# Recurrence of the last state-space attention: decays in PSUM, units of 1024 elements in two halves of the feature tiles

## Chip, cores and metric

One core of one Trainium2 chip. The metric is the device time of one execution in microseconds (us), the median of three runs. TensorE (PE) does the matmuls, VectorE (DVE) and ScalarE (ACT) and GpSimd (POOL) work on rows of 128 partitions, SyncE (SP) issues the transfers. SBUF is the working memory; PSUM has 8 banks of 512 float32 per partition and takes the results of the matmuls. GpSimd works on SBUF alone in this kernel.

## What is computed

A decoder of 4 layers (attention, cross attention, feed-forward, each followed by a residual sum and a layer norm) on x of 16 sequences x 128 tokens x 256 features. The change lies in the attention of the last layer, a Mamba block: 512 inner features, 16 states per feature.

```
x_in, z = split(x @ in_proj_w);  x_in = silu(conv(x_in) + conv_b)
delta_in, Bp, Cp = split(x_in @ x_proj_w)
delta = softplus(delta_in @ dt_proj_w + dt_proj_b);  A = -exp(A_log)
step t:  h = exp(dt * A) * h + dt * bt * xt          # h: 512 features x 16 states
         y = sum over states (h * ct) + D * xt
out = (y * silu(z)) @ out_proj_w
```

## The kernel before

The 16 sequences are worked in 4 groups of 4 sequences. A group holds T = 4 x 128 = 512 tokens in the free dimension, and `l3_attn` (its engine programs are at L1975 to L2191) runs once for each group. Its 512 inner features are DT_ = 4 feature tiles of 128 partitions. So one state of one group is 128 partitions x 2048 elements (4 tiles x 512 tokens), and the recurrence over time is a scan along the free dimension, one for each of the STATES = 16 states, with zeros put into the decays at each sequence's first token.

For one state s (a unit of 2048 elements) the work passes through all engines:

- TensorE, `spread_out(s)` (L2041 to L2051): row s of B and row s of C are spread over all partitions by a bf16 matmul each (L2049), into bank 4 + s % 2 (B) and bank 6 + s % 2 (C).
- ScalarE (L2101): the decays exp(dt * a), four activations of 512 elements into SBUF; then (L2104) a copy of the C row from PSUM into `c_row`.
- VectorE: the drive, `dtu` times the B row read from PSUM (L2153); a memset of the 16 first tokens in the decays (L2157); the scan (L2162), whose two inputs, decay and drive, both lie in SBUF.
- GpSimd (L2186): state times the C row, 2048 elements, into `out`.
- TensorE, `add_up(s)` (L2035 to L2040): four float32 matmuls with the identity add `out` to banks 0 to 3, one bank for each feature tile, over the 16 states. A float32 matmul shows as two MATMUL records.

decay, drive, state and out are double-buffered in one SBUF tile, `room` (`l_attn_room` in the trace). Each engine works through its own instruction list in order and waits on semaphores. The order on TensorE is written out by hand:

```
spread_out(0)
spread_out(1)
for s in range(STATES):
    if s + 2 < STATES:
        spread_out(s + 2)
    add_up(s)
```

`spread_out(s)` waits for the drive and the C copy of state s - 2, `add_up(s)` for `out` of state s. On ScalarE the decays of state s wait for the scan and for the GpSimd product of state s - 2. After the 16 states VectorE waits until all are summed and does the gate, for each feature tile u * d + bank (L2168) and times silu(z) (L2170); then TensorE projects to the tokens (L167) and `Finish` does the layer norm.

Of the kernel before, what the change touches and what calls it, by code (L numbers as in the profile page):

```python
# [9 lines left out]
ALU = mybir.AluOpType  # L10
# [3 lines left out]
P = 128  # L14
NB = 4
# [1956 lines left out]
def l3_attn(net, prefetch):  # L1972
# [6 lines left out]
    with ExitStack() as sub:  # L1979
# [18 lines left out]
            for k in range(6))  # L1998
        ring = [room[:, k * DT_ * T:(k + 1) * DT_ * T].rearrange("p (m t) -> p m t", m=DT_)
                for k in range(8)]  # L2000
        Y = (4, 5, 6, 7)
        decay, drive, state, out = ring[0:2], ring[2:4], ring[4:6], ring[6:8]
        (zeros_ready, in_in_psum, in_taken, conv_ready, u_ready,
         x_in_psum, delta_ready, bc_ready, dt_in_psum, positive_ready, exp_ready, log_ready, dt_ready, a_ready, b_in_psum, c_in_psum, drive_ready,
         c_ready, decay_ready, state_ready, out_ready, summed, yz_ready, y_ready,
         dve_steps, act_steps) = net.signals(30)[4:]
        finish = Finish(net, net.signals(4), banks=(2, 3))
        with nc.Block() as block:
# [5 lines left out]
            def _(pe):  # L2014
# [20 lines left out]
                def add_up(s):  # L2035
                    pe.wait_ge(out_ready, s + 1)
                    for m in range(DT_):
                        mm = pe.matmul(net.banks[m][:], net.ident[:], out[s % 2][:, m, :],  # L2038
                                       start=s == 0, stop=s == STATES - 1)
                    mm.then_inc(summed, 1)  # L2040

                def spread_out(s):


                    if s >= 2:
                        pe.wait_ge(drive_ready, s - 1)
                        pe.wait_ge(c_ready, s - 1)
                    for bank, col, done in ((4, s, b_in_psum), (6, STATES + s, c_in_psum)):
                        pe.matmul(net.banks[bank + s % 2][:],  # L2049
                                  pick[:, col:col + 1].broadcast_to([PARTS, P]),  # L2050
                                  bc[:], start=True, stop=True).then_inc(done, 1)  # L2051

                spread_out(0)
                spread_out(1)
                for s in range(STATES):
                    if s + 2 < STATES:
                        spread_out(s + 2)
                    add_up(s)
# [6 lines left out]
            def _(act):  # L2065
# [30 lines left out]
                for s in range(STATES):  # L2096
                    if s >= 2:
                        act.wait_ge(state_ready, s - 1)
                        act.wait_ge(out_ready, s - 1)
                    for m in range(DT_):  # L2100
                        nc.scalar.activation(decay[s % 2][:, m, :], dt[:, m, :], ACT.Exp,  # L2101
                                             scale=a[:, m * STATES + s:m * STATES + s + 1]).then_inc(decay_ready, 1)
                    act.wait_ge(c_in_psum, s + 1)
                    nc.scalar.copy(c_row[s % 2][:], net.banks[6 + s % 2][:]).then_inc(c_ready, 1)  # L2104
# [3 lines left out]
            def _(dve):  # L2108
# [40 lines left out]
                for s in range(STATES):  # L2149
                    dve.wait_ge(b_in_psum, s + 1)  # L2150
                    if s >= 2:
                        dve.wait_ge(state_ready, s - 1)
                    tt(drive[s % 2], dtu[:],  # L2153
                       net.banks[4 + s % 2][:].unsqueeze(1).broadcast_to([P, DT_, T]),
                       ALU.mult).then_inc(drive_ready, 1)
                    dve.wait_ge(decay_ready, DT_ * (s + 1))
                    chain(nc.vector.memset(decay[s % 2].rearrange("p m (b t) -> p (m b) t", b=NB)[:, :, 0],  # L2157
                                           0.0))
                    dve.wait_ge(drive_ready, s + 1)
                    if s >= 2:  # L2160
                        dve.wait_ge(out_ready, s - 1)
                    nc.vector.tensor_tensor_scan(state[s % 2].rearrange("p m t -> p (m t)"),  # L2162
                                                 decay[s % 2].rearrange("p m t -> p (m t)"),
                                                 drive[s % 2].rearrange("p m t -> p (m t)"),
                                                 0.0, ALU.mult, ALU.add).then_inc(state_ready, 1)
                dve.wait_ge(summed, STATES)
                for m in range(DT_):
                    chain(stt(out=u[:, m, :], in0=u[:, m, :], scalar=w["d"][:, m:m + 1],  # L2168
                              in1=net.banks[m][:], op0=ALU.mult, op1=ALU.add))
                    tt(dtu[:, m, :], u[:, m, :], zs[:, m, :], ALU.mult).then_inc(yz_ready, 1)  # L2170
# [7 lines left out]
            @block.gpsimd  # L2178
            def _(pool):
                nc.gpsimd.memset(padded, 0.0).then_inc(zeros_ready, 1)  # L2180
                for s in range(STATES):
                    pool.wait_ge(state_ready, s + 1)
                    pool.wait_ge(c_ready, s + 1)
                    if s >= 2:
                        pool.wait_ge(summed, s - 1)
                    nc.gpsimd.tensor_tensor(out[s % 2], state[s % 2],  # L2186
                                            c_row[s % 2][:].unsqueeze(1).broadcast_to([P, DT_, T]),
                                            ALU.mult).then_inc(out_ready, 1)
# [565 lines left out]
```

## Time and profile before

| | us |
|---|---|
| median of 3 runs | 3968.24 (3954.43 to 3971.59) |
| the profiled execution | 3968.99 |
| its span, first to last instruction | 3967.0 |
| first drive of a group to its projection, first group | 156.64 |
| the same, each of the three other groups | 155.63 |

The span is 2.0 us shorter than the time of its execution, which stands 0.8 us above the median. The two rows on the groups are read from the starts of instructions: the group's first L2153 and the first L167 after the gate. In the trace a row of the timeline gives start, duration, engine, line, operation, output<-inputs, how many are merged, and in brackets the idle time before it with what ended it. Matmul records are pipelined: their starts are measured, their ends are modelled and overlap the next one.

### The profile page before, as it was taken

What the parts mean: (1) busy time and instruction counts of PE and PEld (TensorE: products, weight loads), DVE (VectorE), ACT (ScalarE), POOL (GpSimd) and SP (SyncE); (2) the same over time, 40 slices, a digit from 0 to 9 for tenths busy, and PEclk for the clock granted to TensorE, in tenths of its full rate; (3) what the DMA queues carried; (4) which work ended last, traced back from release to release, by engine and by line L of the source; (5) the groups of instructions that cost most, each with busy time, mean ns of one, the idle gap of its engine ahead of it and who ended that gap; (6) DMA issues with size and microseconds to landing.
All of it is one profiled execution on the core that took longest, in us unless ns stands there. A gap on an engine that the chain in (4) does not pass through costs nothing. (4 is left out here: it accounts for less than half of the span.)

```text
span 3967.0 us, 36524 instructions
## 1 busy us (share of the span) xinstructions
PE 2621.9 (66%) x14174; PEld 1662.1 (42%) x14174; DVE 1886.1 (48%) x2927; ACT 933.6 (24%) x1455; POOL 618.0 (16%) x365
## 2 busy tenths in 40 slices
PE   3887657674926750299467778755666667567887
PEld 2554434444825640288235555622322323234443
DVE  1453323431233358400653342349678595974454
ACT  1223222220102122022223221123232332322222
POOL 0000000003030012100100002114224051331221
PEclk7998878877966655699678879877788888777988
DMA  9000010004630000254100012600000000000000
GB/s 313 1 8 13 1 43 1 1 9 163 219 95 19 1 2 0 111 195 150 38 16 1 1 44 94 209 27 0 0 0 0 0 0 0 0 24 11 1 1 22
DMA packets 93434, 182.04 MB, mean 46 GB/s; under 512 B 8144, under 2 KB 79056, under 8 KB 87376
## 3 DMA queue, kind: packets, MB, share of 16 engines
q1 hardware_dynamic: 85584, 158.74, 11.8%
q0 software_dynamic: 7680, 20.98, 1.7%
q8 instruction: 113, 1.85, 0.2%
q14 instruction: 57, 0.47, 0.0%
HBM read 124.12 MB, written 55.57 MB: 45 GB/s over the span
## 5 line engine op out<-in xcount | busy, mean ns | idle before, releaser
L2038 PE MATMUL bank<-l_attn_room,identity 128*128 128x512 f32 x512 | 345.2, 837 | 219.4 <-POOL l_attn_room L2186 219.4
L2162 DVE TENSOR_TENSOR_SCAN l_attn_room<-l_attn_room 128x2048 f32<-128x2048 f32 x64 | 413.8, 6466 | 3.4
L2186 POOL TENSOR_TENSOR l_attn_room<-l_attn_room,l_attn_c_on_all_rows 128x2048 f32<-128x2048 f32 x64 | 288.6, 4510 | 543.7 <-DVE l_attn_room L2162 543.7
L158 PE MATMUL bank<-x_features,weights 128*128 128x512 f32 x608 | 303.8, 657 | 64.7 <-PEq L121 52.6
L2038 PEld LDWEIGHTS bank<-l_attn_room,identity 128*128 128x128 f32 x512 | 132.0, 270 | 413.0 <-POOL l_attn_room L2186 256.4
L2101 ACT ACTIVATE l_attn_room<-l_attn_step,l_attn_minus_exp_a_log 128x512 f32<-128x512 f32 x256 | 163.7, 710 | 352.5 <-POOL l_attn_room L2186 335.2
L158 PEld LDWEIGHTS bank<-x_features,weights 128*128 128x128 f32 x608 | 127.4, 212 | 224.7 <-issue 216.4
L335 DVE TENSOR_REDUCE negmax_slots<-bank 128x16 f32<-128x2048 f32 x48 | 110.1, 2293 | 192.3 <-PE bank L270 192.3
L2305 PE MATMUL bank<-l_ffn_hidden_parts,l_ffn_sign_weights 128*128 128x512 bf16 x768 | 166.4, 379 | 0.0
L149 PE MATMUL bank<-identity,x_tokens 128*128 128x128 f32 x288 | 62.2, 373 | 149.9 <-DVE x_tokens L197 147.8
L208 ACT ACTIVATE ln_rstd<-ln_inverse_var 128x4 f32<-128x4 f32 x48 | 9.9, 205 | 607.5 <-DVE ln_inverse_var L194 583.8
L158 PE MATMUL bank<-l_ffn_tile_xT,l_ffn_tile_weights 128*128 128x256 f32 x664 | 151.2, 383 | 1.0 <-issue 0.6
L167 PE MATMUL bank<-l_ffn_tile_weights,l_ffn_hidden 128*128 128x256 f32 x664 | 149.3, 379 | 0.0
L2153 DVE TENSOR_TENSOR l_attn_room<-l_attn_step_times_input,bank 128x2048 f32<-128x2048 f32 x64 | 144.5, 2258 | 0.1
L167 PE MATMUL bank<-weights,x_features 128*128 128x256 f32 (+2 forms) x448 | 127.7, 442 | 13.9 <-PEq L121 10.2
L158 PEld LDWEIGHTS bank<-l_ffn_tile_xT,l_ffn_tile_weights 128*128 128x128 f32 x664 | 127.2, 192 | 19.4 <-issue 1.3
L167 PEld LDWEIGHTS bank<-l_ffn_tile_weights,l_ffn_hidden 128*128 128x128 f32 x664 | 123.5, 190 | 15.4
L149 PEld LDWEIGHTS bank<-identity,x_tokens 128*128 128x128 f32 x288 | 44.9, 187 | 168.7 <-DVE x_tokens L197 110.7
L167 PEld LDWEIGHTS bank<-weights,x_features 128*128 128x128 f32 x448 | 95.3, 249 | 47.2 <-issue 34.2
L2305 PEld LDWEIGHTS bank<-l_ffn_hidden_parts,l_ffn_sign_weights 128*128 128x128 bf16 x768 | 75.2, 98 | 90.6
L892 POOL DMA_INDIRECT l_ffn_tile_weights<-expert_slots,l_ffn_slot_number x48 | 46.3, 964 | 388.0 <-DMA expert_slots<-l_ffn_tile_y 374.0
L1397 PE MATMUL bank<-identity,l_xattn_numerator 128*128 128x128 f32 x32 | 7.9, 428 | 144.6 <-DVE l_xattn_numerator L1454 144.6
(496 smaller groups left out, 4634.4 us busy)
## 6 DMA issues: line engine op xcount, KB each, us to landing
l_ffn_tile_weights<-l_ffn_experts SPq DMA_DIRECT2D x15, 2180.0 KB, 8.9
ffn_experts_tile_weights<-l_ffn_experts_experts SPq DMA_DIRECT2D x23, 1024.0 KB, 5.6
expert_slots<-zeros SPq DMA_DIRECT2D x8, 2048.0 KB, 17.0
l_ffn_tile_weights<-l_ffn_experts SPq DMA_DIRECT2D x23, 512.0 KB, 4.4
l_ffn_tile_x<-expert_slots SPq DMA_DIRECT2D x38, 256.0 KB, 2.8
expert_slots<-l_ffn_tile_y SPq DMA_DIRECT2D x38, 256.0 KB, 5.0
expert_slots<-zeros SPq DMA_DIRECT2D x1, 5888.0 KB, 29.3
l_ffn_experts_tile_x<-expert_slots SPq DMA_DIRECT2D x23, 256.0 KB, 2.7
```

Of the source, the lines that this page charges most:

```text
L149: mm = pe.transpose(net.banks[banks[f]][:, seq(b)], src[:, b, f * P:(f + 1) * P], net.ident[:])
L158: mm = pe.matmul(out, w[:, f, m * P:(m + 1) * P], src[:, f, :], start=start and f == 0, stop=stop and f == k - 1)
L167: mm = pe.matmul(out, srcT[:, f, seq(b)], w[:, f, :], start=start and f == 0, stop=stop and f == k - 1)
L208: nc.scalar.activation(net.rstd[:], net.rvar[:], ACT.Sqrt).then_inc(self.rstd_ready, 1)
L335: nc.vector.reduce_max(net.negmax[b % 2][:, :, SHIFT_ROW].rearrange("p (t r) -> p r t", t=4), self.scores.rearrange("p r (t k) -> p r t k" ...
L892: nc.gpsimd.indirect_dma_start(self.rows[k][:, b, :], None, net.slots_dram, bass.IndirectOffsetOnAxis(ap=self.slot_no[k][:, b:b + 1], axis ...
L2038: mm = pe.matmul(net.banks[m][:], net.ident[:], out[s % 2][:, m, :], start=s == 0, stop=s == STATES - 1)
L2101: nc.scalar.activation(decay[s % 2][:, m, :], dt[:, m, :], ACT.Exp, scale=a[:, m * STATES + s:m * STATES + s + 1]).then_inc(decay_ready, 1)
L2153: tt(drive[s % 2], dtu[:], net.banks[4 + s % 2][:].unsqueeze(1).broadcast_to([P, DT_, T]), ALU.mult).then_inc(drive_ready, 1)
L2162: nc.vector.tensor_tensor_scan(state[s % 2].rearrange("p m t -> p (m t)"), decay[s % 2].rearrange("p m t -> p (m t)"), drive[s % 2].rearra ...
L2186: nc.gpsimd.tensor_tensor(out[s % 2], state[s % 2], c_row[s % 2][:].unsqueeze(1).broadcast_to([P, DT_, T]), ALU.mult).then_inc(out_ready, 1)
L2305: mm = pe.matmul(net.banks[bank[8 + m]][:], w1[:, k, m * P:(m + 1) * P], part[:, k, :], start=k == 0 and i == 0, stop=k == 7 and i == 2)
```

## The change

The unit becomes half a state: 2 feature tiles, 1024 elements, and there are UNITS = 32, first the 16 states of tiles 0 and 1, then the 16 states of tiles 2 and 3. The decays go to PSUM (banks 2 and 3, or 4 and 5, by turns). The B row has one bank (6) and the C row one bank (7), where each had two. `spread_out` is issued one unit ahead and not two. On ScalarE the wait for the GpSimd product moves from ahead of the decays to ahead of the C copy. The gate is a function: tiles 0 and 1 are gated behind the scan of unit 17, and `add_up(16)`, which starts the sums in banks 0 and 1 anew, waits for them (`y_taken`); tiles 2 and 3 are gated at the end.

```diff
@@ -1996,14 +1996,15 @@
         conv, delta, ex, one_ex, lost, positive = (
             room[:, at + k * DT_ * T:at + (k + 1) * DT_ * T].rearrange("p (m t) -> p m t", m=DT_)
             for k in range(6))
-        ring = [room[:, k * DT_ * T:(k + 1) * DT_ * T].rearrange("p (m t) -> p m t", m=DT_)
-                for k in range(8)]
+        ring = [room[:, k * 2 * T:(k + 1) * 2 * T].rearrange("p (m t) -> p m t", m=2) for k in range(6)]
         Y = (4, 5, 6, 7)
-        decay, drive, state, out = ring[0:2], ring[2:4], ring[4:6], ring[6:8]
+        drive, state, out = ring[0:2], ring[2:4], ring[4:6]
+        decay, B_ROW, C_ROW = [net.psum[:, 2:4, :], net.psum[:, 4:6, :]], 6, 7
+        UNITS = 2 * STATES
         (zeros_ready, in_in_psum, in_taken, conv_ready, u_ready,
          x_in_psum, delta_ready, bc_ready, dt_in_psum, positive_ready, exp_ready, log_ready, dt_ready, a_ready, b_in_psum, c_in_psum, drive_ready,
-         c_ready, decay_ready, state_ready, out_ready, summed, yz_ready, y_ready,
-         dve_steps, act_steps) = net.signals(30)[4:]
+         c_ready, decay_ready, state_ready, out_ready, summed, yz_ready, y_ready, y_taken,
+         dve_steps, act_steps) = net.signals(31)[4:]
         finish = Finish(net, net.signals(4), banks=(2, 3))
         with nc.Block() as block:
             @block.sync
@@ -2032,30 +2033,30 @@
                 pe.wait_ge(positive_ready, DT_)
                 pe.wait_ge(exp_ready, DT_)
 
-                def add_up(s):
-                    pe.wait_ge(out_ready, s + 1)
-                    for m in range(DT_):
-                        mm = pe.matmul(net.banks[m][:], net.ident[:], out[s % 2][:, m, :],
+                def add_up(n):
+                    s = n % STATES
+                    pe.wait_ge(out_ready, n + 1)
+                    if n == STATES:
+                        pe.wait_ge(y_taken, 2)
+                    for j in range(2):
+                        mm = pe.matmul(net.banks[j][:], net.ident[:], out[n % 2][:, j, :],
                                        start=s == 0, stop=s == STATES - 1)
                     mm.then_inc(summed, 1)
 
-                def spread_out(s):
-
-
-                    if s >= 2:
-                        pe.wait_ge(drive_ready, s - 1)
-                        pe.wait_ge(c_ready, s - 1)
-                    for bank, col, done in ((4, s, b_in_psum), (6, STATES + s, c_in_psum)):
-                        pe.matmul(net.banks[bank + s % 2][:],
-                                  pick[:, col:col + 1].broadcast_to([PARTS, P]),
+                def spread_out(n):
+                    s = n % STATES
+                    if n:
+                        pe.wait_ge(drive_ready, n)
+                        pe.wait_ge(c_ready, n)
+                    for bank, col, done in ((B_ROW, s, b_in_psum), (C_ROW, STATES + s, c_in_psum)):
+                        pe.matmul(net.banks[bank][:], pick[:, col:col + 1].broadcast_to([PARTS, P]),
                                   bc[:], start=True, stop=True).then_inc(done, 1)
 
                 spread_out(0)
-                spread_out(1)
-                for s in range(STATES):
-                    if s + 2 < STATES:
-                        spread_out(s + 2)
-                    add_up(s)
+                for n in range(UNITS):
+                    if n + 1 < UNITS:
+                        spread_out(n + 1)
+                    add_up(n)
                 pe.wait_ge(yz_ready, DT_)
                 for b in range(NB):
                     project_tokens(pe, net.banks[Y[b]][:, 0:D], dtu, b, w_out).then_inc(y_ready, 1)
@@ -2093,15 +2094,18 @@
                 load_table(net, ACT.Exp)
                 act.wait_ge(dt_ready, 1)
                 act.wait_ge(a_ready, 1)
-                for s in range(STATES):
-                    if s >= 2:
-                        act.wait_ge(state_ready, s - 1)
-                        act.wait_ge(out_ready, s - 1)
-                    for m in range(DT_):
-                        nc.scalar.activation(decay[s % 2][:, m, :], dt[:, m, :], ACT.Exp,
+                for n in range(UNITS):
+                    s, half_ = n % STATES, n // STATES
+                    if n >= 2:
+                        act.wait_ge(state_ready, n - 1)
+                    for j in range(2):
+                        m = 2 * half_ + j
+                        nc.scalar.activation(decay[n % 2][:, j, :], dt[:, m, :], ACT.Exp,
                                              scale=a[:, m * STATES + s:m * STATES + s + 1]).then_inc(decay_ready, 1)
-                    act.wait_ge(c_in_psum, s + 1)
-                    nc.scalar.copy(c_row[s % 2][:], net.banks[6 + s % 2][:]).then_inc(c_ready, 1)
+                    act.wait_ge(c_in_psum, n + 1)
+                    if n >= 2:
+                        act.wait_ge(out_ready, n - 1)
+                    nc.scalar.copy(c_row[n % 2][:], net.banks[C_ROW][:]).then_inc(c_ready, 1)
                 finish.run_act(act)
 
             @block.vector
@@ -2146,28 +2150,35 @@
                 chain(tt(dt[:], dt[:], lost, ALU.subtract))
                 nc.vector.engine_nop().then_inc(dt_ready, 1)
                 chain(tt(dtu[:], dt[:], u[:], ALU.mult))
-                for s in range(STATES):
-                    dve.wait_ge(b_in_psum, s + 1)
-                    if s >= 2:
-                        dve.wait_ge(state_ready, s - 1)
-                    tt(drive[s % 2], dtu[:],
-                       net.banks[4 + s % 2][:].unsqueeze(1).broadcast_to([P, DT_, T]),
+                def gate(half_):
+                    dve.wait_ge(summed, STATES * (half_ + 1))
+                    for j in range(2):
+                        m = 2 * half_ + j
+                        stt(out=u[:, m, :], in0=u[:, m, :], scalar=w["d"][:, m:m + 1], in1=net.banks[j][:],
+                            op0=ALU.mult, op1=ALU.add).then_inc(y_taken, 1)
+                        dve.wait_ge(y_taken, m + 1)
+                        tt(dtu[:, m, :], u[:, m, :], zs[:, m, :], ALU.mult).then_inc(yz_ready, 1)
+
+                for n in range(UNITS):
+                    half_ = n // STATES
+                    dve.wait_ge(b_in_psum, n + 1)
+                    if n >= 2:
+                        dve.wait_ge(state_ready, n - 1)
+                    tt(drive[n % 2], dtu[:, 2 * half_:2 * half_ + 2, :],
+                       net.banks[B_ROW][:].unsqueeze(1).broadcast_to([P, 2, T]),
                        ALU.mult).then_inc(drive_ready, 1)
-                    dve.wait_ge(decay_ready, DT_ * (s + 1))
-                    chain(nc.vector.memset(decay[s % 2].rearrange("p m (b t) -> p (m b) t", b=NB)[:, :, 0],
-                                           0.0))
-                    dve.wait_ge(drive_ready, s + 1)
-                    if s >= 2:
-                        dve.wait_ge(out_ready, s - 1)
-                    nc.vector.tensor_tensor_scan(state[s % 2].rearrange("p m t -> p (m t)"),
-                                                 decay[s % 2].rearrange("p m t -> p (m t)"),
-                                                 drive[s % 2].rearrange("p m t -> p (m t)"),
+                    dve.wait_ge(decay_ready, 2 * (n + 1))
+                    chain(nc.vector.memset(decay[n % 2].rearrange("p m (b t) -> p (m b) t", b=NB)[:, :, 0], 0.0))
+                    dve.wait_ge(drive_ready, n + 1)
+                    if n >= 2:
+                        dve.wait_ge(out_ready, n - 1)
+                    nc.vector.tensor_tensor_scan(state[n % 2].rearrange("p m t -> p (m t)"),
+                                                 decay[n % 2].rearrange("p m t -> p (m t)"),
+                                                 drive[n % 2].rearrange("p m t -> p (m t)"),
                                                  0.0, ALU.mult, ALU.add).then_inc(state_ready, 1)
-                dve.wait_ge(summed, STATES)
-                for m in range(DT_):
-                    chain(stt(out=u[:, m, :], in0=u[:, m, :], scalar=w["d"][:, m:m + 1],
-                              in1=net.banks[m][:], op0=ALU.mult, op1=ALU.add))
-                    tt(dtu[:, m, :], u[:, m, :], zs[:, m, :], ALU.mult).then_inc(yz_ready, 1)
+                    if n == STATES + 1:
+                        gate(0)
+                gate(1)
 
                 def add(b):
                     dve.wait_ge(y_ready, b + 1)
@@ -2178,13 +2189,13 @@
             @block.gpsimd
             def _(pool):
                 nc.gpsimd.memset(padded, 0.0).then_inc(zeros_ready, 1)
-                for s in range(STATES):
-                    pool.wait_ge(state_ready, s + 1)
-                    pool.wait_ge(c_ready, s + 1)
-                    if s >= 2:
-                        pool.wait_ge(summed, s - 1)
-                    nc.gpsimd.tensor_tensor(out[s % 2], state[s % 2],
-                                            c_row[s % 2][:].unsqueeze(1).broadcast_to([P, DT_, T]),
+                for n in range(UNITS):
+                    pool.wait_ge(state_ready, n + 1)
+                    pool.wait_ge(c_ready, n + 1)
+                    if n >= 2:
+                        pool.wait_ge(summed, n - 1)
+                    nc.gpsimd.tensor_tensor(out[n % 2], state[n % 2],
+                                            c_row[n % 2][:].unsqueeze(1).broadcast_to([P, 2, T]),
                                             ALU.mult).then_inc(out_ready, 1)
     net.end_sublayer()
```

## Rows read from the trace of the kernel before

**Rows 1.** The page: the costliest groups; columns busy us, mean ns, idle before.

```profile
L2038 PE MATMUL bank<-l_attn_room,identity 128*128 128x512 f32 x512 | 345.2, 837 | 219.4 <-POOL l_attn_room L2186 219.4
L2162 DVE TENSOR_TENSOR_SCAN l_attn_room<-l_attn_room 128x2048 f32<-128x2048 f32 x64 | 413.8, 6466 | 3.4
L2186 POOL TENSOR_TENSOR l_attn_room<-l_attn_room,l_attn_c_on_all_rows 128x2048 f32<-128x2048 f32 x64 | 288.6, 4510 | 543.7 <-DVE l_attn_room L2162 543.7
...
L2101 ACT ACTIVATE l_attn_room<-l_attn_step,l_attn_minus_exp_a_log 128x512 f32<-128x512 f32 x256 | 163.7, 710 | 352.5 <-POOL l_attn_room L2186 335.2
...
L2153 DVE TENSOR_TENSOR l_attn_room<-l_attn_step_times_input,bank 128x2048 f32<-128x2048 f32 x64 | 144.5, 2258 | 0.1
```

**Rows 2.** The timeline, start of the first group, VectorE and GpSimd.

```profile
2680.92 2.29 DVE L2148 TENSOR_TENSOR l_attn_step_times_input<-l_attn_step,l_attn_conv_silu 128x2048 f32<-128x2048 f32 x1
...
2683.25 2.29 DVE L2153 TENSOR_TENSOR l_attn_room<-l_attn_step_times_input,bank 128x2048 f32<-128x2048 f32 x1
...
2685.64 4.42 DVE L2162 TENSOR_TENSOR_SCAN l_attn_room<-l_attn_room 128x2048 f32<-128x2048 f32 x1
...
2690.15 4.50 POOL L2186 TENSOR_TENSOR l_attn_room<-l_attn_room,l_attn_c_on_all_rows 128x2048 f32<-128x2048 f32 x1 [69.56 <-DVE l_attn_room L2162]
...
2692.34 6.59 DVE L2162 TENSOR_TENSOR_SCAN l_attn_room<-l_attn_room 128x2048 f32<-128x2048 f32 x1
```

**Rows 3.** The timeline, one state in the middle of the group, all engines.

```profile
2765.69 6.73 PE L2038 MATMUL bank<-l_attn_room,identity 128*128 128x512 f32 x8 [3.04 <-POOL l_attn_room L2186]
...
2769.84 2.26 DVE L2153 TENSOR_TENSOR l_attn_room<-l_attn_step_times_input,bank 128x2048 f32<-128x2048 f32 x1
2769.99 4.52 POOL L2186 TENSOR_TENSOR l_attn_room<-l_attn_room,l_attn_c_on_all_rows 128x2048 f32<-128x2048 f32 x1 [4.36 <-DVE l_attn_room L2162]
...
2772.18 6.61 DVE L2162 TENSOR_TENSOR_SCAN l_attn_room<-l_attn_room 128x2048 f32<-128x2048 f32 x1
2772.25 0.60 PE L2049 MATMUL bank<-l_attn_b_and_c_parts,l_attn_pick_row 96*128 96x512 bf16 x2
...
2774.56 3.70 PE L2038 MATMUL bank<-l_attn_room,identity 128*128 128x512 f32 x8 [1.71 <-POOL l_attn_room L2186]
...
2778.10 0.60 PE L2049 MATMUL bank<-l_attn_b_and_c_parts,l_attn_pick_row 96*128 96x512 bf16 x2
...
2778.71 2.26 DVE L2153 TENSOR_TENSOR l_attn_room<-l_attn_step_times_input,bank 128x2048 f32<-128x2048 f32 x1
```

**Rows 4.** The rows of L2049: duration ns min/median/max.

```profile
L2049 PE MATMUL bank<-l_attn_b_and_c_parts,l_attn_pick_row x128: 376/380/634, 2672.9 to 3514.6; 96*128 96x512 bf16 x128
```

**Rows 5.** Shorter operations of the same kinds, elsewhere: groups by shape.

```profile
L1472 POOL TENSOR_TENSOR l_xattn_exp_k_v<-l_xattn_exp_k,ctx_features 128x512 f32<-128x512 f32 x8 | 9.3, 1180 | 3.2 <-ACT l_xattn_exp_k L1408 3.2
L976 DVE TENSOR_TENSOR_SCAN l_ffn_cumulated<-not_first_block,l_ffn_slots 128x128 f32<-128x128 f32 x2 | 0.8, 424 | 0.1
```

**Rows 6.** The timeline, end of the first group.

```profile
2816.53 6.60 DVE L2162 TENSOR_TENSOR_SCAN l_attn_room<-l_attn_room 128x2048 f32<-128x2048 f32 x1
...
2827.77 6.41 PE L2038 MATMUL bank<-l_attn_room,identity 128*128 128x512 f32 x8 [3.46 <-POOL l_attn_room L2186]
...
2834.21 0.75 DVE L2168 SCALAR_TENSOR_TENSOR l_attn_conv_silu<-l_attn_conv_silu,weights,bank 128x512 f32<-128x512 f32 x1 [11.08 <-PE bank L2038]
...
2839.89 8.94 PE L167 MATMUL bank<-weights,l_attn_step_times_input 128*128 128x256 f32 x32 [5.72 <-DVE l_attn_step_times_input L2170]
```

**Rows 7.** Windows: length; busy PE, PEld, DVE, ACT, POOL; granted clock; DMA.

```profile
2683.25:2839.89 156.64, 97.51 (x156) 37.31 (x156) 144.51 (x56) 47.53 (x79) 72.16 (x16) 0.73 0.00 0
```

**Rows 8.** Windows of 1 us inside the recurrence, the same columns.

```profile
2764.00:2765.00 1.00, 0.00 (x0) 0.00 (x0) 1.00 (x1) 0.00 (x0) 1.00 (x1) 0.99 0.00 0
2765.00:2766.00 1.00, 0.31 (x1) 0.32 (x2) 1.00 (x1) 0.27 (x1) 0.63 (x1) 0.50 0.00 0
...
2770.00:2771.00 1.00, 1.00 (x3) 0.37 (x2) 1.00 (x1) 0.00 (x0) 1.00 (x1) 0.50 0.00 0
...
2772.00:2773.00 1.00, 0.85 (x3) 0.10 (x1) 0.95 (x3) 0.00 (x0) 1.00 (x1) 1.00 0.00 0
```

## The prediction, written before the changed kernel was run

> **What bounds the kernel now.** I read the costliest groups of the page first, then the timeline of one state, then short windows for the clock. The scan is the largest VectorE item and has almost no idle time before it: 64 scans, 413.8 us, 3.4 us idle, while ScalarE and GpSimd wait 335 and 544 us [rows 1]. So VectorE sets the pace: drive to drive 8.87 us for a state [rows 3]. What another engine does beside it costs nothing.
>
> Two things stand out. The first scan of a group takes 4.42 us, the second 6.59 us at the same shape [rows 2]. GpSimd's product starts at 2690.15 and ends at 2694.65; the scan beside it starts at 2692.34 and ends at 2698.93, which is 4.28 us behind the product's end. The scan does its work once the product is out of the way. 4 scans at 4.42 and 60 at 6.60 make the 413.8 us; the stretching is 60 x 2.18 = 131 us. Yet the drive, one input in SBUF and one in PSUM, starts 0.15 us ahead of the product, and neither is longer for it: 2.26 us and 4.52 us [rows 3], against 2.29 us for a product of two SBUF inputs without GpSimd, and 4.50 us [rows 2].
>
> **The change, part by part.**
>
> *Scan.* With the decays in PSUM a scan has one SBUF input, as the drive has. I take the stretching as gone. From 0.424 us at 128 elements [rows 5] and 4.42 us at 2048 [rows 2] a scan of 1024 takes 0.42 + 896 x 2.08 ns = 2.29 us. No row shows a scan from PSUM. The nearest row, the drive, says no dearer; the far end is twice as long, 4.58 us. I take 2.29.
>
> *Drive and memset.* Drive start to scan start is 2772.18 - 2769.84 = 2.34 us [rows 3]. Half the elements: at least 1.17, at most 2.34; most of it goes by the element (2.26 us for 2048, nearly half of the scan's 2.08 ns each), so 1.27 with a fixed part of 0.2. The unit is then 1.27 + 2.29 - 0.08 (the next drive starts that much ahead of the scan's end) = 3.48 us of VectorE. 32 of them are 111.4 us, against 2823.13 - 2683.25 = 139.9 us now, from the first drive to the end of the last scan [rows 2, 6]. That is the gain that the change offers: 28 us a group.
>
> The Trainium skill speaks against it ("VectorE: DVE Perf Modes", the section on the TRN2 errata): 58 fixed cycles for an SBUF source, 120 for a PSUM source, 62 cycles or an estimated 0.065 us more for a scan. By that, 60 scans on the path would give 4 us back. The drive's rows (2.26 from PSUM, 2.29 from SBUF) don't show it, and the sum leaves it out.
>
> *GpSimd.* Between 1.18 us at 512 [rows 5] and 4.51 at 2048 [rows 1]: 2.29 us for 1024. It has 4.36 us idle a state now; two products a unit pair are 4.58 of about 8.2.
>
> *ScalarE.* The same number of decays, and 16 more copies of a C row for a group. Even at the 0.71 us of a decay they are 45 us in all, hidden by the 335 us in which the decays wait [rows 1]. The decays of unit n + 2 can start with the end of scan n and are wanted 4 us or more later: cost nothing. The C copy's wait on the product of n - 2 is met by then.
>
> *TensorE, and the new wait.* B has one bank, and `spread_out` is one unit ahead. TensorE's list runs: sums of n, B and C rows of n + 2. Its sums of n wait for the product of n, and behind them stands the B row that the drive of n + 2 waits for. So a loop closes over two units:
>
> scan 2.29; to the product's start 0.09 [rows 2]; product 2.29; to the sums 0.05 [rows 3]; two sums, half of 2778.10 - 2774.56 [rows 3], 1.77; the B row's matmul 0.38 [rows 4]; to VectorE 0.03 [rows 6]; drive to scan 1.27. Together **8.17 us for two units**, 4.08 each, above VectorE's 3.48. Before, a B row was ready a whole state early. VectorE will idle about 0.6 us ahead of each drive.
>
> This holds with TensorE at 2.4 GHz. The same eight records take 6.56 us from start to start at the lower clock (2765.69 to 2772.25) [rows 3], so sums 3.28 and B row 0.63 [rows 4]: **9.93 us**, 4.97 each. Today the clock costs nothing, since VectorE does not wait for TensorE; now TensorE is in the loop. After an idle stretch the granted clock falls to 0.50, it comes back to 1.00 after a stretch of work [rows 8], and over the first group it is 0.73 [rows 7]: between two levels, 1.00 and 0.50, that is 54% of the time low. With the change TensorE works about 2.2 us of each 4.1, so its gaps are about 2 us, where two of them in a row are 3.0 and 1.7 now [rows 3], before the low clock and before the full one. I expect the low clock for a quarter of the time, which is the middle between none and 0.54, rounded down for the shorter gaps. 15 double units then take 15 x (8.17 + 0.25 x 1.76) = 129.2 us; the first two units 7.0.
>
> *The gate of tiles 0 and 1.* It leaves the end and goes behind scan 17, where it holds TensorE's `add_up(16)` until the second bank is read. The whole gate is 2839.89 - 2834.21 = 5.68 us for eight operations [rows 6], 0.71 each, so half is 2.84, and the bank is read one operation before: 2.13. Then 1.77 + 0.38 and two handovers, 0.08, to drive 18, so 4.4 us behind scan 17, where the loop alone has 0.5. Cost 3.9 us, at the low clock (TensorE has been idle about 5 us) 5.6; I take 4.7.
>
> *The end.* Now from the last scan's end, 2823.13, to the projection, 2839.89: 16.8 us [rows 6]. Then: 0.09 + product 2.29 + 0.05 + four records 2.0 to 3.4 + 0.03 + half the gate 2.84 = 7.3 to 8.7; I take 8.3.
>
> **Sum.** A group: 7.0 + 129.2 + 4.7 + 8.3 = 149.2 us, against 156.64 once and 155.63 three times. Four groups: 597 against 623.5, 27 us less. Nothing outside this stretch changes. 3968.99 - 27 = 3942 for an execution like the profiled one; the median stands 0.8 lower, so **3941 us**. Most of the 112 us (28 a group) that VectorE is spared go into waits for the B row.
>
> **The rivals.** 0.5% (20 us) is about what a measurement of this kernel can tell from no change.
>
> *VectorE keeps the pace.* If product, sums or handovers are together 1.2 us shorter than priced, the loop is under VectorE's 2 x 3.48 and hides. 111.4 + 2.8 + 7.3 = 121.5 a group, 137 us less: 3831. For it: the idle of ScalarE and GpSimd. Against: all terms of the loop have rows. Chance 0.10.
>
> *TensorE stays at the low clock.* 7.0 + 15 x 9.93 + 5.6 + 8.7 = 170.3 a group, 58 us more: **4026, slower**. The place is the two sums and the B row in the loop. It decides from 47% on, where a double unit reaches 9.0 us and the group its present 155.9. For it: half of the first group is at that clock today [rows 7]. Against: at the low clock TensorE works 4.1 us of 5.0, which brings it back. Chance 0.08.
>
> *The scan still waits for the product*, or is longer from PSUM. If it waits: 0.09 + 2.29 + 2.29 = 4.67 us a unit, 3.5 + 31 x 4.67 + 4.7 + 8.3 = 161.3, 22 us more: 3990. Against: the drive beside the product. The Trainium skill ("SBUF — State Buffer", Who interferes with whom) says that a VectorE instruction with at most one SBUF input does not contend with GpSimd, so by it this rival is out. The trace agrees for the drive (2.26 us) and has no such scan. At twice the length, VectorE alone would take 5.8 us a unit, some 170 us more, which I give hardly any weight. Chance 0.16, of that 0.03 within 0.5%.
>
> *My forecast*, a loop through TensorE with the clock between: with no low clock 7.0 + 122.6 + 3.9 + 7.3 = 140.8, so 3908; at 0.54 of low clock 7.0 + 136.8 + 5.6 + 8.7 = 158.1, so 3977. Chance 0.66, split 0.44 and 0.22 at 3948.
>
> **The numbers.** Faster 0.44 + 0.10 = 0.54; same 0.22 + 0.03 = 0.25; slower 0.08 + 0.13 = 0.21. The range leaves out the VectorE case and the low clock and takes in my forecast and the waiting scan: 3895 to 3995.
>
> **What would show it.** Scans of 1024 at 2.29 us throughout, not 3.4 or more. VectorE idle ahead of the drives, released by TensorE, about 0.6 us for 30 units a group (4 groups x 30 x 0.8 = some 100 us in all with the low clock); none of it would mean the VectorE case. Starts of every second drive 8.2 us apart at granted clock 1.00 and 9.9 at 0.50. A hole of 4 to 6 us ahead of drive 18. Last scan to projection 7 to 9 us. I am wrong in mechanism if VectorE has no such idle time, or if it is released by ScalarE or GpSimd.

## The result and the profile after

The changed kernel takes 3989.88 us (median of 4 runs, 3985.09 to 3992.79), against 3968.05 for the kernel before (3954.43 to 3971.59). The ratio is 1.006, interval 1.0041 to 1.008: slower by 0.6%, where 3941 us and "faster" were forecast. In three more rounds of both on another occasion (c1, below) it was 3983.28 against 3967.54, ratio 1.0052, interval 1.0021 to 1.0082. Single executions of one kernel lie 20 us and more apart, so ratios count here, not single times. The profiled execution took 3992.79 us, its span is 3990.8.

The costliest groups on the page of the changed kernel, to be held against [rows 1]; the columns are busy us, mean ns, idle before:

```profile
L2042 PE MATMUL bank<-l_attn_room,identity 128*128 128x512 f32 x512 | 329.1, 777 | 245.9 <-POOL l_attn_room L2197 214.3
L2197 POOL TENSOR_TENSOR l_attn_room<-l_attn_room,l_attn_c_on_all_rows 128x1024 f32<-128x1024 f32 x128 | 300.3, 2346 | 581.4 <-DVE l_attn_room L2175 581.4
...
L2175 DVE TENSOR_TENSOR_SCAN l_attn_room<-bank,l_attn_room 128x1024 f32<-128x1024 f32 x128 | 293.1, 2290 | 5.1 <-DVE bank L2171 0.7
...
L2167 DVE TENSOR_TENSOR l_attn_room<-l_attn_step_times_input,bank 128x1024 f32<-128x1024 f32 x128 | 154.6, 1208 | 148.7 <-PE bank L2052 148.6
```

The change did what it is built to do: all 128 scans take 2.29 us, 293 us of VectorE in place of 414. What it gained there is in the last column of the last row. The drives, which waited for nothing before (0.1 us), now wait 148.6 us for TensorE's B row (L2052). VectorE is no longer what sets the pace.

The timeline shows where. The same kernel, two units and the drives of the next two:

```profile
2703.31 1.22 DVE L2167 TENSOR_TENSOR l_attn_room<-l_attn_step_times_input,bank 128x1024 f32<-128x1024 f32 x1 [1.21 <-PE bank L2052]
...
2704.64 2.29 DVE L2175 TENSOR_TENSOR_SCAN l_attn_room<-bank,l_attn_room 128x1024 f32<-128x1024 f32 x1
...
2706.85 1.20 DVE L2167 TENSOR_TENSOR l_attn_room<-l_attn_step_times_input,bank 128x1024 f32<-128x1024 f32 x1
2707.01 2.35 POOL L2197 TENSOR_TENSOR l_attn_room<-l_attn_room,l_attn_c_on_all_rows 128x1024 f32<-128x1024 f32 x1 [2.48 <-DVE l_attn_room L2175]
...
2709.41 2.92 PE L2042 MATMUL bank<-l_attn_room,identity 128*128 128x512 f32 x4 [2.42 <-POOL l_attn_room L2197]
...
2712.14 1.06 PE L2052 MATMUL bank<-l_attn_b_and_c_parts,l_attn_pick_row 96*128 96x512 bf16 x2
2712.80 1.22 DVE L2167 TENSOR_TENSOR l_attn_room<-l_attn_step_times_input,bank 128x1024 f32<-128x1024 f32 x1 [2.37 <-PE bank L2052]
```

Read it as a chain: the scan at 2704.64 ends at 2706.93, the product starts 0.08 later, the sums 0.05 behind it, the B row (2712.14) only behind the sums, the next but one drive 0.66 after the B row's start. VectorE idles 2.37 us ahead of that drive and not at all ahead of the one between. Drives to the next but one lie 8.33 us apart where TensorE's sums and B row run at granted clock 1.00 (2694.98 to 2703.31, the pair before this one), 9.49 here, and up to 10.66 (drives 1 to 3 of the third group).

From the starts in the timelines, in us for a group (first drive to projection; the four groups of the profiled execution):

| for one group | before | after |
|---|---|---|
| first drive to last scan's end | 139.9 in each | 156.2, 157.4, 153.6, 155.4 |
| last scan's end to projection | 16.8, then 15.75 | 7.5, 7.6, 9.2, 7.4 |
| sum | 156.6, then 155.6; together 623.5 | 163.7, 165.0, 162.8, 162.8; together 654.3 |
| drives 0 to 2 | | 10.35, 10.30, 10.33, 10.32 |
| drives 2 to 16 (7 pairs) | | 65.5, 67.3, 66.3, 66.7 |
| drives 18 to 30 (6 pairs) | | 58.2, 57.9, 54.7, 56.1 |
| drive 17 to 18, with the gate | | 11.4, 11.3, 11.6, 11.6 |

The groups take 31 us more; about 7 us of that come back outside them, between the groups and after the last, since the spans differ by 23.8. What lies ahead of the first group is the same program in every kernel here, yet the first drive starts anywhere from 2657 us (e4) to 2690 us (e3) in the profiled executions. Much of the spread of single times comes from there, so the lengths of the groups are the steadier measure.

The clock over parts of that stretch, windows of the changed kernel with the columns of [rows 7]:

```profile
2737.50:2741.00 3.50, 3.50 (x6) 1.07 (x6) 0.80 (x1) 0.00 (x0) 2.34 (x1) 0.52 0.00 0
2741.00:2747.75 6.75, 2.98 (x9) 1.26 (x8) 6.45 (x6) 3.68 (x6) 2.35 (x1) 1.00 0.00 0
2747.75:2751.25 3.50, 3.50 (x7) 1.30 (x6) 0.78 (x2) 0.00 (x0) 2.34 (x1) 0.52 0.00 0
2751.25:2758.00 6.75, 3.17 (x9) 1.26 (x8) 6.67 (x6) 3.67 (x6) 2.36 (x1) 1.00 0.01 2
...
2700.00:2830.00 130.00, 77.56 (x157) 28.32 (x158) 97.10 (x83) 47.52 (x79) 62.05 (x27) 0.85 0.00 0
```

The first column after the length is TensorE's busy time, the third VectorE's. In the stretches at 0.52 TensorE works all of the time and VectorE 0.8 of 3.5 us; in those at 1.00 TensorE works less than half and VectorE nearly always. So the low clock falls where TensorE is what all wait for. Over the 130 us the clock is 0.85, the low level 30% of the time.

The pair of drives shown above (9.49 us) says the same: from the first drive to the product's end, and from there to the next but one drive,

```profile
2703.31:2709.36 6.05, 2.60 (x7) 0.88 (x6) 5.96 (x6) 3.58 (x6) 3.57 (x2) 1.00 0.00 0
2709.36:2712.80 3.44, 3.38 (x6) 1.11 (x6) 1.08 (x1) 0.00 (x0) 2.28 (x1) 0.64 0.00 0
```

Worked out in the same way for all 52 pairs behind the first of each group and outside the gate: the low level takes 28% of their time (2.6 us of a pair), but 63% of the stretch from the product's end to the drive, in which VectorE waits for TensorE.

### The profile page after: what moved, and what is told of

Its sections match the earlier page's. It is cut to its first block and busy times, and to the rows that moved or that the text cites. A ratio compares the mean times of both kernels' runs of the same rounds, so it can differ in the third digit from the quotient of the medians.

```text
span 3990.8 us, 37380 instructions
## 1 busy us (share of the span) xinstructions
PE 2620.5 (66%) x14254; PEld 1653.3 (41%) x14302; DVE 1786.3 (45%) x3119; ACT 973.6 (24%) x1519; POOL 629.5 (16%) x429
## 5 line engine op out<-in xcount | busy, mean ns | idle before, releaser
L2042 PE MATMUL bank<-l_attn_room,identity 128*128 128x512 f32 x512 | 329.1, 777 | 245.9 <-POOL l_attn_room L2197 214.3
L2197 POOL TENSOR_TENSOR l_attn_room<-l_attn_room,l_attn_c_on_all_rows 128x1024 f32<-128x1024 f32 x128 | 300.3, 2346 | 581.4 <-DVE l_attn_room L2175 581.4
L2175 DVE TENSOR_TENSOR_SCAN l_attn_room<-bank,l_attn_room 128x1024 f32<-128x1024 f32 x128 | 293.1, 2290 | 5.1 <-DVE bank L2171 0.7
L2042 PEld LDWEIGHTS bank<-l_attn_room,identity 128*128 128x128 f32 x512 | 111.1, 234 | 393.1 <-POOL l_attn_room L2197 273.3
L2167 DVE TENSOR_TENSOR l_attn_room<-l_attn_step_times_input,bank 128x1024 f32<-128x1024 f32 x128 | 154.6, 1208 | 148.7 <-PE bank L2052 148.6
L2103 ACT ACTIVATE bank<-l_attn_step,l_attn_minus_exp_a_log 128x512 f32<-128x512 f32 x256 | 166.9, 686 | 41.5 <-DVE l_attn_room L2175 24.0
L2108 ACT COPY l_attn_c_on_all_rows<-bank 128x512 f32<-128x512 f32 x128 | 74.9, 585 | 360.2 <-PE bank L2052 360.2
L2052 PE MATMUL bank<-l_attn_b_and_c_parts,l_attn_pick_row 96*128 96x512 bf16 x256 | 95.6, 462 | 52.3 <-DVE l_attn_room L2167 43.0
```

Of the source, the lines that this page charges most:

```text
L2042: mm = pe.matmul(net.banks[j][:], net.ident[:], out[n % 2][:, j, :], start=s == 0, stop=s == STATES - 1)
L2052: pe.matmul(net.banks[bank][:], pick[:, col:col + 1].broadcast_to([PARTS, P]), bc[:], start=True, stop=True).then_inc(done, 1)
L2103: nc.scalar.activation(decay[n % 2][:, j, :], dt[:, m, :], ACT.Exp, scale=a[:, m * STATES + s:m * STATES + s + 1]).then_inc(decay_ready, 1)
L2108: nc.scalar.copy(c_row[n % 2][:], net.banks[C_ROW][:]).then_inc(c_ready, 1)
L2167: tt(drive[n % 2], dtu[:, 2 * half_:2 * half_ + 2, :], net.banks[B_ROW][:].unsqueeze(1).broadcast_to([P, 2, T]), ALU.mult).then_inc(drive_ ...
L2175: nc.vector.tensor_tensor_scan(state[n % 2].rearrange("p m t -> p (m t)"), decay[n % 2].rearrange("p m t -> p (m t)"), drive[n % 2].rearra ...
```

## Experiments

Theory A says that the loop through TensorE sets the pace and that its low clock stretches it. The rivals are named in each expectation. All ratios are to the kernel before, run in the same rounds. e1 to e4 ran on one occasion (before: 3967.8 us), e5 to e7 and c1 on another (3967.54).

### e1: the B and C rows ahead of the sums

```diff
                 spread_out(0)
+                spread_out(1)
                 for n in range(UNITS):
-                    if n + 1 < UNITS:
-                        spread_out(n + 1)
+                    if n + 2 < UNITS:
+                        spread_out(n + 2)
                     add_up(n)
```

> The changed kernel with TensorE's list in another order: spread_out(n + 2) stands ahead of add_up(n), so that the B and C rows of the next but one unit no longer stand behind the sums of unit n. Nothing else differs. Theory A (the loop scan, product, sums, B row, drive sets the pace): VectorE's idle time ahead of the drives falls from 148.6 us to under 20, a unit takes 3.5 us of VectorE, a group 32 x 3.5 = 112, plus gate 4.4 and end 7.5, some 124 us instead of 163.6; 3830 to 3860 us. Theory B (the cost lies in the halved units themselves: more instructions and handovers, slower PSUM operands): no change, 3990 us, with the idle time elsewhere.

Measured: 3838.76 us, ratio 0.9703 (0.9656 to 0.975). Groups of 124.2 to 124.7 us. Two rows of its page:

```profile
L2176 DVE TENSOR_TENSOR_SCAN l_attn_room<-bank,l_attn_room 128x1024 f32<-128x1024 f32 x128 | 293.2, 2290 | 5.1 <-DVE bank L2172 0.7
...
L2168 DVE TENSOR_TENSOR l_attn_room<-l_attn_step_times_input,bank 128x1024 f32<-128x1024 f32 x128 | 153.2, 1197 | 0.4
```

A unit of its timeline:

```profile
2702.23 1.20 DVE L2168 TENSOR_TENSOR l_attn_room<-l_attn_step_times_input,bank 128x1024 f32<-128x1024 f32 x1
...
2703.48 0.61 PE L2052 MATMUL bank<-l_attn_b_and_c_parts,l_attn_pick_row 96*128 96x512 bf16 x2 [0.21 <-DVE l_attn_room L2168]
...
2704.79 1.98 PE L2042 MATMUL bank<-l_attn_room,identity 128*128 128x512 f32 x4 [0.71 <-POOL l_attn_room L2198]
...
2705.73 1.20 DVE L2168 TENSOR_TENSOR l_attn_room<-l_attn_step_times_input,bank 128x1024 f32<-128x1024 f32 x1
```

The idle time ahead of the drives is 0.4 us instead of 148.7. The B row is written as soon as the drive before it has read the bank (2703.48), 2.25 us before the next drive needs it, and the sums come behind. A unit takes 3.50 us. The sums and the product lost nothing by it. Theory A holds and theory B falls: the halved units cost what was priced, and the order of two items in TensorE's list cost 151 us (3989.88 - 3838.76; the groups add up to 654.3 and 497.7 us, 157 apart). It also settles that one bank for the B row is enough; what hurt was not the lost bank but what stood ahead of its next use.

### e2 and e7: TensorE kept at its full clock

The extra matmuls multiply by a zero matrix `nil` and add zero to the sums. The lines that allocate and clear `nil` are left out here. The first unit of either half has no extra matmuls.

```diff
+                    if n % STATES:
+                        for k in range(FILL):          # FILL = 4; e7: FILL if n % 2 else 2 * FILL
+                            pe.matmul(net.banks[k % 2][:], nil[:], bc[:], start=False, stop=False)
                     add_up(n)
```

> The changed kernel with four extra bf16 matmuls by a zero matrix ahead of the wait for the product in add_up(n), added to the sums (they add zero); they fill TensorE's idle time and should keep its clock at 1.00. Theory A1 (the low clock lies on the loop and explains that two units take 9.3 us instead of 8.3): granted clock of the stage above 0.95, two units 8.3 us, 14 us less a group, 3935 us. Theory A2 (the clock is off the loop; 9.3 has another cause): the clock rises and the time stays at 3990 us or grows by the fillers that come late.

> e2_filler with 8 zero matmuls ahead of the sums of even units (where TensorE idles 2.4 us and more) and 4 ahead of the odd ones. Theory A1 (the low clock inside the loop makes 9.3 us out of 8.3): granted clock of the stage 0.95 or more, drives 2 to 17 in 62.5 us (15 x 8.33 / 2), groups of 150 us, 3935 us. Theory A2 (what e2_filler gained is from something else): the clock rises further, the time does not fall below that of e2_filler, 3950 us.

Measured: e2 3950.44 us, ratio 0.9974 (0.9945 to 1.0003), groups of 154 to 157 us (its profiled execution took 3965.62). e7 3941.57 us, ratio 0.9921 (0.9888 to 0.9954), groups of 148.6 to 148.9 us. The same window as above, of e2, of e7, and the drives on the page of e7:

```profile
2700.00:2830.00 130.00, 99.21 (x280) 37.93 (x279) 104.00 (x89) 50.22 (x85) 65.84 (x28) 0.92 0.00 0
```

```profile
2700.00:2830.00 130.00, 109.67 (x348) 43.09 (x347) 109.12 (x92) 52.57 (x88) 69.04 (x30) 0.97 0.00 0
```

```profile
L2173 DVE TENSOR_TENSOR l_attn_room<-l_attn_step_times_input,bank 128x1024 f32<-128x1024 f32 x128 | 155.5, 1215 | 87.9 <-PE bank L2054 87.8
```

Work is added to TensorE and the kernel gets faster: with the clock at 0.85, 0.92 and 0.97 the groups take 163.6, 155.1 and 148.7 us on average. e2 reached about half of what was expected of it (0.92 instead of above 0.95, 8.5 us a group instead of 14): some of its pairs are 8.34 us and others still near 10. In e7 all pairs but one behind the gate are 8.34 or 8.35 us (50.06 us for six in two of the groups, 50.07 and 50.40 in the others), so 8.34 is the loop at the full clock. Its drives 2 to 17 take 62.3 us, where 62.5 was expected. A1 holds. What is left in e7, 88 us of waiting for the B row, is mostly the loop as such, and e1 takes that away.

### e3 and e6: the gate reads the banks first

```diff
                     for j in range(2):
                         m = 2 * half_ + j
                         stt(out=u[:, m, :], ..., in1=net.banks[j][:], ...).then_inc(y_taken, 1)
+                    for j in range(2):
+                        m = 2 * half_ + j
                         dve.wait_ge(y_taken, m + 1)
                         tt(dtu[:, m, :], u[:, m, :], zs[:, m, :], ALU.mult).then_inc(yz_ready, 1)
```

The hole that it aims at, in the timeline of the changed kernel:

```profile
2765.34 2.29 DVE L2175 TENSOR_TENSOR_SCAN l_attn_room<-bank,l_attn_room 128x1024 f32<-128x1024 f32 x1
2767.55 0.72 DVE L2157 SCALAR_TENSOR_TENSOR l_attn_conv_silu<-l_attn_conv_silu,weights,bank 128x512 f32<-128x512 f32 x1
2767.71 2.34 POOL L2197 TENSOR_TENSOR l_attn_room<-l_attn_room,l_attn_c_on_all_rows 128x1024 f32<-128x1024 f32 x1 [1.16 <-DVE l_attn_room L2175]
2768.30 2.29 DVE L2160 TENSOR_TENSOR l_attn_step_times_input<-l_attn_conv_silu,l_attn_silu_z 128x512 f32<-128x512 f32 x1
2770.52 0.73 DVE L2157 SCALAR_TENSOR_TENSOR l_attn_conv_silu<-l_attn_conv_silu,weights,bank 128x512 f32<-128x512 f32 x1
2771.29 0.69 DVE L2160 TENSOR_TENSOR l_attn_step_times_input<-l_attn_conv_silu,l_attn_silu_z 128x512 f32<-128x512 f32 x1
2771.41 3.75 PE L2042 MATMUL bank<-l_attn_room,identity 128*128 128x512 f32 x4 [7.92 <-DVE l_attn_conv_silu L2157]
2774.95 0.71 PE L2052 MATMUL bank<-l_attn_b_and_c_parts,l_attn_pick_row 96*128 96x512 bf16 x2
2775.48 1.22 DVE L2167 TENSOR_TENSOR l_attn_room<-l_attn_step_times_input,bank 128x1024 f32<-128x1024 f32 x1 [3.50 <-PE bank L2052]
```

The product with silu(z) has two SBUF inputs and starts beside GpSimd's product: 2.29 us, against 0.69 for the same instruction at 2771.29. TensorE sits idle for 7.92 us until the second bank is read, and then the sums run at the low clock, 3.54 us to the B row.

> The changed kernel with the gate's two reads of the banks first and its two products with silu(z) behind them. Theory A (TensorE's wait for y_taken is on the path, and it is late because the product with silu(z), two SBUF inputs, waits 1.6 us for GpSimd): the second read ends 2.2 us earlier, the hole between drive 17 and drive 18 shrinks from 11.5 to 9.3 us, 9 us less in all, 3981 us. Theory B (the hole is set by VectorE's own gate work): no change, 3990 us.

> e1_rows_first with the gate's two reads first. TensorE no longer holds VectorE there, so only what VectorE itself does counts: the first product with silu(z) starts 0.7 us later beside the same GpSimd product and waits 0.7 us less. From drive 17 to drive 18 7.2 us instead of 7.9; 3 us less in all, 3836 us, which the rounds cannot tell from 3839. A rival: TensorE's wait for y_taken still holds a drive, then the hole falls by 2 us or more, as in e3_gate_reads_first.

Measured: e3 3970.44 us, ratio 1.0015 (0.9987 to 1.0044); drive 17 to drive 18 is 9.25 us in all four groups, 2.2 less than in the changed kernel, as theory A has it. That is 9 us; the rest of the 13 to 20 us between its median and the two of the changed kernel (3981 was expected) lies in the pairs and in the spread of the executions, and I make nothing of it. e6 3833.17 us, ratio 0.9673 (0.964 to 0.9705): the hole is 7.10 us instead of 7.87, as expected, so with e1's order TensorE's wait for the gate no longer holds VectorE. The 6 us between e6 and e1 are no more than their executions spread. e6 is the fastest kernel of the study, though not distinguishable from e1, and both are faster than the kernel before and the changed one.

### e4 and e5: the decays in SBUF

```diff
-        ring = [... for k in range(6)]
-        decay, B_ROW, C_ROW = [net.psum[:, 2:4, :], net.psum[:, 4:6, :]], 6, 7
+        ring = [... for k in range(8)]
+        decay, B_ROW, C_ROW = ring[6:8], 6, 7
```

e4 is that in the changed kernel, e5 in e1.

> The changed kernel with the decays in SBUF again; units of 1024, one bank each for B and C and TensorE's order stay. Theory A: scans that start while GpSimd's product runs wait for its end, about 1.2 us for every second unit; all of these lie on the loop of the odd units, up to 1.2 x 64 = 77 us more, 4030 to 4067 us. Theory B (what PSUM gave is hidden by TensorE's loop): 3990 us, the waiting eats idle time only.

> TensorE's order of e1_rows_first, with the decays in SBUF. It measures what PSUM gives once TensorE's loop is gone. Theory A: a scan that starts beside GpSimd's product waits for its end, so a unit is product 2.35 + scan 2.29 + handovers = 4.7 us instead of 3.5; 31 units x 1.2 = 37 us more a group, 148 in all, 3987 us: the whole gain of e1_rows_first is gone. Theory B (the gain of e1_rows_first is from TensorE's order alone, whatever the decays lie in): 3839 us.

Measured: e4 4022.69 us, ratio 1.0174 (1.0126 to 1.0222), groups of 169 to 172 us. e5 3968.91 us, ratio 1.0014 (0.9994 to 1.0033), groups of 156.4 to 158.4 us. The pages of e4 and of e5, and a unit of e5's timeline:

```profile
L2175 DVE TENSOR_TENSOR_SCAN l_attn_room<-l_attn_room 128x1024 f32<-128x1024 f32 x128 | 358.8, 2803 | 9.4 <-DVE l_attn_room L2171 0.8
...
L2167 DVE TENSOR_TENSOR l_attn_room<-l_attn_step_times_input,bank 128x1024 f32<-128x1024 f32 x128 | 154.9, 1210 | 109.6 <-PE bank L2052 108.2
```

```profile
L2176 DVE TENSOR_TENSOR_SCAN l_attn_room<-l_attn_room 128x1024 f32<-128x1024 f32 x128 | 423.4, 3308 | 9.4 <-DVE l_attn_room L2172 0.8
```

```profile
2720.46 2.36 POOL L2198 TENSOR_TENSOR l_attn_room<-l_attn_room,l_attn_c_on_all_rows 128x1024 f32<-128x1024 f32 x1 [2.23 <-DVE l_attn_room L2176]
...
2721.58 3.38 DVE L2176 TENSOR_TENSOR_SCAN l_attn_room<-l_attn_room 128x1024 f32<-128x1024 f32 x1
...
2724.89 1.19 DVE L2168 TENSOR_TENSOR l_attn_room<-l_attn_step_times_input,bank 128x1024 f32<-128x1024 f32 x1
```

e5 against e1 is what PSUM is worth once the loop is gone: 3968.91 - 3838.76 = 130 us, and the scans show it, 423.4 - 293.2 = 130.2 us; the four groups together are 131 us longer. e5 is as fast as the kernel before, so the halved units and TensorE's new order bring nothing without PSUM. e5's scan ends at 2724.96, 2.14 us behind the product's end, where a scan alone takes 2.29. I had expected 3987 from a full 2.29 behind the product; a unit is 4.58 us and not 4.7. Theory A holds in direction and in mechanism, and is 18 us too high in size. e4 came out at 4023, just below its range of 4030 to 4067: the scans are 358.8 - 293.1 = 66 us longer, and the drives' waiting is 40 us shorter (108.2 against 148.6). The four groups together are 28 us longer than in the changed kernel. (The profiled execution of e4 took 3995.78, 27 us under its median; its first group starts 28 us earlier than that of the changed kernel, in a part that both share.) More than half of PSUM's worth there was hidden by TensorE's loop, so theory B was partly right for e4: its waiting eats idle time too.

### c1: the changed kernel once more

> The changed kernel as it is, once more, on the chip and in the rounds of the three kernels beside it, since its executions and those of its variants differ by 20 us and more between each other. 3990 us, 20 us above the kernel before, groups of 163 us.

Measured: 3983.28 us (3956.48 to 3999.41, 10 runs), ratio 1.0052 (1.0021 to 1.0082), groups of 161.6 to 165.0 us. The sign holds: slower by half a per cent, 16 us where 20 was expected.

## Why the prediction was wrong, point by point

**Right.** Scans of 2.29 us throughout; the loop scan, product, sums, B row, drive over two units, and that it would take VectorE's place; at the full clock 8.33 to 8.34 us against 8.17 (product 2.35 instead of 2.29, sums 1.82 instead of 1.77, drive to scan 1.33 instead of 1.27). The idle time sits ahead of the drives and is released by TensorE, as forecast; it is 148.6 us instead of some 100, and it falls ahead of every second drive (60 waits of 2.5 us on average), where the forecast had 0.6 us ahead of each. The end of a group took 7.9 us on average against 8.3. ScalarE cost nothing, and GpSimd nothing beyond its product in the loop. A price for a PSUM source did not show: 2.290 us for all 128 scans with one input in PSUM and one in SBUF, and 2.291 us is what the two SBUF scans of the kernel before give at 1024, interpolated.

The forecast of the case without the loop, 121.5 us a group and 3831 us, was met by e1 with 124.4 and 3839. To give it only a chance of 0.10 was right for the changed kernel: nothing in the diff takes the B row out of the loop.

**Wrong: the price of the low clock**, "15 double units then take 15 x (8.17 + 0.25 x 1.76) = 129.2 us". The share of time was near (0.25 forecast, 0.28 in the pairs behind the first, 0.30 over the 130 us), the low pair was near (9.93 forecast, 10.35 measured in the first pair). What failed is the product of the two. I spread the penalty evenly over the time. But the low stretches fall on TensorE's work, as the windows show (3.50 busy of 3.50 at 0.52, 2.98 of 6.75 at 1.00), and its work is what stands in the loop: 63% of the stretch from product to drive is at the low level. The pairs behind the first are 9.48 us on average (66.5 for seven, 56.7 for six), which is 1.14 over 8.34, or 57% of the full penalty of 2.0, at 28% of the time. For a group: the first pair and the 13 others are 133.5 us, with 8.34 for the pair that holds the gate 141.9, against 129.2: 12.7 more. Of these 2.6 are the loop's own terms (8.34 - 8.17, 15 times), 10 the clock. e7 checks it: the 13 pairs lose 13 x 1.14 = 14.8 us to the low clock, and with the clock at 0.97 the groups of e7 are 163.6 - 148.7 = 14.9 us shorter. That 148.7 is next to my 149.2 is chance: without any low clock my own sum was 140.8.

**Wrong in size: the gate**, "Cost 3.9 us, at the low clock ... 5.6; I take 4.7". Drive 17 to 18 took 11.48 us on average, where a pair at the full clock leaves 8.34 - 3.53 = 4.81: 6.7 us. I had priced its product with silu(z) by a row without GpSimd's product beside it (the end of the group), although I had just read that two SBUF inputs wait for GpSimd. It took 2.29 us instead of 0.69, inside TensorE's wait, so that the second bank was read 3.62 us behind scan 17 and not 2.13. The sums behind it ran at the low clock, 3.54 us, where my 4.7 was a middle between the two levels. The other way went my 0.5 for what the loop alone leaves behind scan 17: at the full clock it is 8.34 - 3.53 - 3.62 = 1.2. Together 2.0 us a group.

Together, for a group: clock 10, the loop's own terms 2.6, gate 2.0, end -0.4 make the 14.4 us between 149.2 and 163.6. Four groups: 57. Outside the groups 6 to 7 us came back, where the forecast says that nothing changes; so 3992.8 - 3942 = 51 us. The clock differs there: from a projection to the next group's first drive it is 77.2, 77.3 and 79.5 us at a low level of 22, 22 and 30% of that time, and 79.9 to 80.4 at 27 to 28% in the kernel before. Whether that is the cause was not tried.

The rivals: the time, 3990, is the figure that I gave for the scan that still waits for the product. It is not that: no scan waited. The number fits and the mechanism doesn't. It also lies inside my range, 3895 to 3995, only because the range took in this rival; my own mechanism ended at 3977. The low clock as a rival had the right mechanism at a price of all pairs low, 4026; the truth lay between it and the forecast, above even the forecast's upper end, which had the low clock for 54% of the time. That end was too low for the same reason as the middle.

By the Trainium skill ("SBUF — State Buffer", Who interferes with whom), a VectorE instruction with at most one SBUF input does not contend with GpSimd, and one with two does when the GpSimd instruction reads SBUF. The runs agree on both: 2.29 us for all scans with the decays in PSUM, up to 3.39 with them in SBUF.

## What to carry to other kernels

When an engine's load is cut, look for the loop that comes next, and count in it what merely stands ahead in an in-order instruction list: here a 0.4 us matmul stood behind a wait for GpSimd's product and 1.8 to 3.5 us of sums, neither of which the drive needed, and moving it ahead turned +0.6% into -3%. When TensorE enters such a loop, price its low clock by the time for which it works at the low level, since the low stretches and the waiting for TensorE coincide: half of the 2.6 low us of a pair is 1.3, near the 1.14 that a pair lost, where I had 0.44. And price a moved instruction by the engines that run beside its new place.

## What the runs showed of the hardware that I had not expected

Work that computes nothing made the kernel faster: 8 and 4 matmuls by zero in TensorE's gaps raised the granted clock from 0.85 to 0.97 and took 15 us off each group (163.6 to 148.7). The clock also took up a rhythm with the loop, some 3.5 us low and 6.75 us full (2737 to 2765 us): in it TensorE worked without a gap, stood idle once for 3.6 to 3.8 us, and the clock fell 0.3 to 0.9 us after its next work began. Twice in this group (2710.3 and 2727.4) it fell behind shorter gaps, of 1.09 and 2.42 us in a row.

A scan that starts while GpSimd's product runs gets a little done beside it: it ended 2.14 us behind the product in e5, where it needs 2.29 alone, and 4.28 where it needs 4.42 in the kernel before [rows 2]. Some 0.15 us of it went by beside the product.
